# Moving the dense groups of a graph network's last layer between stages, with an edge product beside attention and deeper buffers

**Profiler page.** One profiled execution on the slowest core, in us unless ns is written; L12 is line 12 of the kernel. 1 busy time (PEld: TensorE's weight loads), 2 busy tenths in 40 slices (PEclk: granted clock), 3 DMA queues, 4 the chain that ended last, 5 costly groups with the idle time before them and its releaser, 6 DMA issues. The chain is left out here.

```text
span 2831.1 us, 62629 instructions
## 1 busy us (share of the span) xinstructions
PE 2274.0 (80%) x12841; PEld 1721.1 (61%) x12927; DVE 1969.9 (70%) x5149; ACT 1836.3 (65%) x7126; POOL 1706.6 (60%) x1802
## 2 busy tenths in 40 slices
PE   1599999999995656699977878897888869788886
PEld 1276666676664656455555678885666646555554
DVE  6689999999996888699975445554777823333333
ACT  0389999999994666555546657665777734444443
POOL 1177677677774777577724322225666557777776
PEclk9599999999997999799988999999999978898888
DMA  1078888888885777455521268885666622222221
GB/s 35 16 225 270 263 267 261 264 270 260 268 270 164 202 197 201 124 147 147 148 63 65 72 176 228 227 226 156 203 203 199 196 63 69 72 70 72 69 72 54
DMA packets 586428, 463.77 MB, mean 164 GB/s; under 512 B 104785, under 2 KB 482760, under 8 KB 586330
## 3 DMA queue, kind: packets, MB, share of 16 engines
q1 hardware_dynamic: 541992, 375.11, 43.5%
q0 software_dynamic: 43904, 87.26, 11.8%
q10 hardware_dynamic: 462, 0.60, 0.1%
HBM read 233.76 MB, written 231.34 MB: 164 GB/s over the span
## 5 line engine op out<-in xcount | busy, mean ns | idle before, releaser
L962 POOL DMA_INDIRECT dn_XD<-x,dn_ends x196 | 192.6, 983 | 156.5 <-DMA x_own<-dn_XD 106.9
L840 POOL DMA_INDIRECT gi_XS<-tab,gi_src_now x196 | 206.3, 1052 | 102.8 <-issue 58.5
L822 POOL DMA_INDIRECT gc_XS<-tab,gc_src_now x196 | 202.4, 1033 | 102.2 <-PE gc_bank L759 60.8
L962 POOL DMA_INDIRECT dn_XS<-x,dn_ends x196 | 203.4, 1038 | 98.5 <-DMA dn_ends<-ends_i 52.0
L1041 PE MATMUL dn_bank<-pair_mix,dn_YT 128*128 128x256 f32 x784 | 197.0, 395 | 60.4 <-DVE dn_YT L1146 60.4
L2165 POOL DMA_INDIRECT out<-gi_OUT,gi_now x196 | 207.2, 1057 | 59.7 <-issue 59.1
L877 ACT ACTIVATE dn_sp_square<-dn_Y 128x128 f32<-128x128 f32 x784 | 230.5, 303 | 2.0 <-DVE dn_Y L1177 1.8
L822 POOL DMA_INDIRECT s_XS<-tab,s_src_now x196 | 191.4, 977 | 56.2 <-issue 45.1
L822 POOL DMA_INDIRECT ga_XS<-tab,ga_src_now x196 | 186.2, 950 | 62.1 <-issue 56.7
L1041 PEld LDWEIGHTS dn_bank<-pair_mix,dn_YT 128*128 128x128 f32 x784 | 142.0, 191 | 98.6 <-DVE dn_YT L1146 83.1
L857 DVE TENSOR_TENSOR_SCAN gi_AG<-same,gi_AG,gi_MS 128x512 f32<-128x512 f32 (+1 forms) x48 | 61.7, 1285 | 199.8 <-ACT gi_MS L2262 199.8
(11 more groups left out here) (426 smaller groups left out, 8003.1 us busy)
## 6 DMA issues: line engine op xcount, KB each, us to landing
dn_X<-x SPq DMA_DIRECT2D x98, 256.0 KB
tab<-dn_X1R SPq DMA_DIRECT2D x98, 256.0 KB
tab<-dn_H1R SPq DMA_DIRECT2D x98, 256.0 KB
tab<-dn_X2R SPq DMA_DIRECT2D x98, 256.0 KB
tab<-dn_X3R SPq DMA_DIRECT2D x98, 256.0 KB
x_own<-dn_XD SPq DMA_DIRECT2D x98, 128.0 KB
tab<-dn_HR SPq DMA_DIRECT2D x98, 128.0 KB
s_XD<-tab SPq DMA_DIRECT2D x49, 256.0 KB
```

Of the source, the lines that this page charges most:

```text
L822: pool.indirect_dma_start(self.bufs[b][:, j * T:(j + 1) * T], None, self.table, bass.IndirectOffsetOnAxis(ap=self.now[b][:, j:j + 1], axis ...
L840: pool.indirect_dma_start(self.bufs[b][:, j * T:(j + 1) * T], None, self.table, bass.IndirectOffsetOnAxis(ap=self.now[b][:, j:j + 1], axis ...
L962: pool.indirect_dma_start(buf[b][:, j * T:(j + 1) * T], None, x, bass.IndirectOffsetOnAxis(ap=ends[b][:, j, which:which + 1], axis=0)).the ...
```

**Old kernel.**

| | before |
|---|---|
| median of 3 executions (us) | 2841.84 (2836.49 to 2842.34) |
| the profiled execution: time, span (us) | 2832.77, 2831.1 |
| busy over the span: PE, DVE, ACT, POOL | 80%, 70%, 65%, 60% |
| granted TensorE clock, mean | 0.931 |
| moved by DMA | 463.77 MB, 164 GB/s |
| first row of attention's, the combining, the gcn and the last stage (us) | 1429, 1630, 1930, 2269 |

**Reference program.**

```python
# layer 1: three relations, four heads; attention over the incoming edges and the node itself
score = leaky_relu(a_s[src] + a_d[dst]); ex = exp(score - smax[dst])
msg = (ex / denom[dst])[:, :, None] * h[src];  x = layernorm(x + sum of msg per dst + ...)
# layer 2 (gcn)
agg = segment_sum((x * norm)[src], dst);  x = layernorm(x + (agg * norm) @ W2 + b2)
# layer 3
e = (edge_attr_16 @ We1 + be1) @ We2 + be2
pooled = segment_sum(relu(e + x[src]), dst)
h = relu(bn(((1 + eps) * x + pooled) @ Wm1 + bm1)) @ Wm2 + bm2
x = layernorm(x + bn(h))
```

**Patch.** The dense groups leave attention and the combining stage. Gcn hosts the first 49 groups of 512 rows; a new stage between gcn and the last one (`last_gather`) hosts the other 49. This stage also gathers the source rows of the last layer, adds a prepared edge product and stores the sum to `messages`, which the last stage then loads in plain transfers. The edge product (16 features by the folded weight) runs beside attention and is stored to `tab[0]`. Gcn, the new and the last stage have four buffers at their transfers instead of two, and new orders on the engines. `hosted` and `TailInPsum` go.

```diff
-TAIL_FIRST, TAIL_SECOND = 25 * 512, 49 * 256
+TAIL_FIRST = 49 * 512
-def steps(eng, groups, lag, body):
+def steps(eng, groups, lag, body, ring=2):
...
+            return (g, g // ring, g % ring) if 0 <= g < groups else None
...
+class EdgeProduct:
...
+    def store(self, sp):
...
+        for g in range(self.groups):
+            sp.wait_ge(self.taken, g + 1)
+            sp.dma_start(self.k.tab[0][g * W:(g + 1) * W, :].rearrange("(p j) d -> p (j d)", j=G),
+                         self.out[g % 4][:, :]).then_inc(self.stored[g % 4], 16)
...
+    def on_pe(self, pe, count):
...
+                need(pe, self.copied, s - 1)
...
+                    last = self.nc.tensor.transpose(self.turn_banks[s % 2][0:self.A, j * T:(j + 1) * T],
+                                                    rows[:, j, :], self.k.ident[:, :])
...
+                need(pe, self.taken, n - 1)
...
+                    last = self.nc.tensor.matmul(self.product_banks[n % 2][:, at], self.turned_rows[n % 2][:, at],
+                                                 self.k.we[:, :], start=True, stop=True)
...
 attention:
-        tail = TailInPsum(kit, k, ctx, "att", psum[2:7], 0, TAIL_FIRST)
+        edges = EdgeProduct(kit, k, ctx, edge_attr, E, psum[2:4], psum[4:6])
+        AHEAD, BESIDE, LAST = (9, 4, 6), (7, 6), 2
...
+                edges.on_pe(pe, AHEAD[0])
...
+                for guests in AHEAD[1:] + BESIDE:
+                    edges.on_pe(pe, guests)
                     sc.pe_scan(pe)
...
 gat_combine:
-        tail = Tail(kit, k, ctx, "gbt", B[4:8], TAIL_FIRST, TAIL_FIRST + TAIL_SECOND, 2)
...
-                    (1, tail.turn(pe)), (2, tail.project(pe)), (3, product), (1, tail.hidden(pe)), (1, turn_d), (1, turn_v)]))
+                    (3, product), (1, turn_d), (1, turn_v)]))
...
 gcn:
-    LAG = 6
+    LAG = 7
+    RING = 4
...
-        tail = Tail(kit, k, ctx, "gct", B[2:6], TAIL_FIRST + TAIL_SECOND, k.N, G)
+        tail = Tail(kit, k, ctx, "gct", B[2:6], 0, TAIL_FIRST, G, RING)
...
-                    (1, tail.turn(pe)), (2, tail.project(pe)), (2, turn_s), (1, tail.hidden(pe)), (3, product)]))
+                    (2, tail.turn(pe)), (2, turn_s), (3, tail.project(pe)), (2, tail.hidden(pe)), (3, product)]), RING)
...
-                    (2, tail.add(dve)), (4, add_bias), (4, mix), (2, total), (3, tail.scale(dve)), (5, scale)]))
+                    (6, scale), (4, mix), (5, tail.scale(dve)), (2, total), (3, tail.add(dve)), (3, add_bias)]), RING)
...
+def last_gather(kit, k, out):
...
+    RING = 4
...
+                    (1, src_g.fed_stage(pool, lambda g, h, b: [(added, g + 1 - RING)]))]), RING)
...
+                    (0, src_g.feed(sp)), (0, tail.load(sp)), (1, load_e), (4, store), (LAG, tail.store(sp, out))]), RING)
...
+                    (2, tail.turn(pe)), (3, tail.project(pe)), (2, tail.hidden(pe))]), RING)
...
+                    (2, tail.copy_x(act)), (4, tail.spread(act)), (2, tail.relu(act, 0)), (2, tail.relu(act, 1))]), RING)
...
+                    nc.vector.tensor_tensor(SUM[b][:, :], XS[b][:, :], EW[b][:, :], ALU.add).then_inc(added, 1)
...
+                steps(dve, k.NG, LAG, lambda at: rounds(at, [(5, tail.scale(dve)), (3, add_e), (3, tail.add(dve))]), RING)
...
 gin:
-    LAG = 5
+    LAG = 8
+    RING = 4
...
-                    at, [(1, src_g.fed_stage(pool, lambda g, h, b: [(m_sum, g - 1)])), (LAG, put_rows)]))
+                steps(pool, k.NG, LAG, lambda at: rounds(at, [(LAG, put_rows)]), RING)
...
+                    (1, load_s), (1, load_x), (6, load_places)]), RING)
...
-                        nc.tensor.matmul(B[1][:, at], k.we[:, :], EAT[b][:, at], start=True, stop=False)
-                        last = nc.tensor.matmul(B[1][:, at], XS[b][:, at], k.ident[:, :], start=False, stop=True)
+                    turn(nc, k, B[1], XS[b], m_sum)
...
-                    (3, turn_x), (4, hidden), (3, message), (4, project), (1, turn_e)]))
+                    (5, hidden), (3, turn_x), (3, message), (5, project)]), RING)
...
-                    (4, relu_hidden(0, MA, ma_mul, ma)), (3, copy_x), (2, turned_e), (4, relu_hidden(1, MB, mb_mul, mb)),
-                    (3, relu_message), (4, spread)]))
+                    (5, relu_hidden(0, MA, ma_mul, ma)), (5, relu_hidden(1, MB, mb_mul, mb)), (6, spread), (3, copy_x),
+                    (3, relu_message)]), RING)
...
-                    at, [(3, bias_x), (3, total), (3, own), (4, add_x), (4, scale)]))
+                    at, [(6, add_x), (4, total), (4, own), (4, bias_x), (7, scale)]), RING)
```

More of the change, by code:

```diff
@@ L46, in at @@
             g = s - k
-            return (g, g // 2, g % 2) if 0 <= g < groups else None
+            return (g, g // ring, g % ring) if 0 <= g < groups else None
         return at
-    first = lag + 2 + (lag % 2)
-    pairs = (groups - 1 - first) // 2
-    if pairs < 2:
+    first = -(-(lag + 2) // ring) * ring
+    turns = (groups - 1 - first) // ring
+    if turns < 2:
         for s in range(groups + lag):
@@ L57, in steps @@
         body(fixed(s))
-    with eng.Fori(0, pairs) as i:
-        for u in range(2):
+    with eng.Fori(0, turns) as i:
+        for u in range(ring):
             def at(k, u=u):
                 c = first + u - k
-                return i * 2 + c, i + c // 2, c % 2
+                return i * ring + c, i + c // ring, c % ring
             body(at)
-    for s in range(first + 2 * pairs, groups + lag):
+    for s in range(first + ring * turns, groups + lag):
         body(fixed(s))
@@ L1238, with __init__ @@
 class Tail:
-    def __init__(self, kit, k, ctx, name, banks, first, end, n, add_in_sbuf=True):
+    def __init__(self, kit, k, ctx, name, banks, first, end, n, ring=2):
         self.kit, self.k, self.nc, self.n = kit, k, kit.nc, n
@@ L1246, in __init__, with bufs @@
         C = n * D
[L1248 to L1252, removed]
+        def bufs(what, n=2):
+            return [kit.sb(f"{name}_{what}{b}", [T, C], F32, ctx) for b in range(n)]
+        self.ring = ring
+        self.XT, self.MA, self.MB, self.Y = (bufs(w) for w in "XT MA MB Y".split())
+        self.X, self.OUT = bufs("X", ring), bufs("OUT", ring)
         self.t_bank, self.a_bank, self.b_bank, self.o_bank = (bank[:, 0:C] for bank in banks)
         self.norm = Spread(kit, ctx, f"{name}_sp", n)
-        self.x_in, self.stored = ([kit.sem(f"{name}_{w}{b}") for b in range(2)] for w in ("x_in", "stored"))
+        self.x_in, self.stored = ([kit.sem(f"{name}_{w}{b}") for b in range(ring)] for w in ("x_in", "stored"))
         self.turned, self.xt, self.a_mul, self.a, self.b_mul, self.b, self.out_mul, self.y, self.x4 = (
@@ L1265, in stage @@
         def stage(g, h, b):
-            need(sp, self.y, g - 1)
+            need(sp, self.y, g + 1 - self.ring)
             sp.dma_start(self.X[b][:, :], self.at(self.k.tab[3], g)).then_inc(self.x_in[b], 16)
@@ L1279, in finish @@
     def finish(self, eng):
-        for b in range(2):
+        for b in range(self.ring):
             if self.groups > b:
-                eng.wait_ge(self.stored[b], 16 * ((self.groups - b + 1) // 2))
+                eng.wait_ge(self.stored[b], 16 * ((self.groups - b + self.ring - 1) // self.ring))
     def turn(self, pe):
@@ L1376, in rstd @@
     def rstd(self, b):
[L1377 to L1452, removed]
-                at = slice(j * D, (j + 1) * D)
-                last = self.nc.scalar.activation(self.OUT[b][:, at], self.o_banks[b][:, at], ACT.Copy,
-                                                 scale=self.inv[b][:, j:j + 1])
-            last.then_inc(self.x4, 1)
-        return stage
@@ L1460, in hosted @@
-def hosted(tail, stages, duties):
-    for s in range(tail.groups + 3):
-        for place, (lag, stage) in enumerate(stages):
-            for duty in duties.get((s, place), ()):
-                duty()
-            g = s - lag
-            if 0 <= g < tail.groups:
-                stage(g, g // 2, g % 2)
+        return self.norm.rstd[b % 2][:, :].rearrange("p (j a) -> p j a", a=1).to_broadcast([T, self.n, D])
 def two_streams(eng, n1, n2, lag, body):
@@ L1776, in _, with __init__, load, load_last @@
                     (3, take), (2, subtract), (3, select([0, 1])), (1, flow_back), (3, select([2, 3]))]))
-def attention(kit, k, M, out):
+class EdgeProduct:
+    def __init__(self, kit, k, ctx, edge_attr, E, turn_banks, product_banks):
+        self.kit, self.k, self.nc, self.edge_attr, self.E = kit, k, kit.nc, edge_attr, E
+        self.A = edge_attr.shape[1]
+        self.groups = k.NG
+        self.PART = 8
+        self.full = k.NG - 1
+        self.rows = [kit.sb(f"ep_rows{b}", [T, self.PART, G, self.A], F32, ctx) for b in range(2)]
+        self.last_rows = kit.sb("ep_last_rows", [T, G, self.A], F32, ctx)
+        self.turned_rows = [kit.sb(f"ep_turned_rows{b}", [self.A, W], F32, ctx) for b in range(2)]
+        self.out = [kit.sb(f"ep_out{b}", [T, W], F32, ctx) for b in range(4)]
+        self.turn_banks, self.product_banks = turn_banks, product_banks
```

(243 more changed lines are left out.)

171 lines of the change are left out of this document (65 added, 106 removed).

**Predicted.** Each of the last four stages was taken to end by another limit: scan chain, TensorE and DMA, TensorE, GpSimd's transfers. Terms -56 - 50 - 17 + 68 = -55 us took 2842 to 2787 us, range 2725 to 2865.

**Effect.** The edit saved 5.1% of the run time.

The changed kernel takes 2694.03 us, median of 4 runs (2690.07 to 2697.16), against 2839.16 us before on the same chip: a ratio of 0.9492 (95% interval 0.9468 to 0.9516), 145 us less, and below the forecast range. Up to the end of attention's messages nothing moved (1429 us before, 1430 after).

The account below looks back on a forecast made before the run.

Parts of the forecast that it names:

- The combining stage: 50 us forecast: Combining stage: without half a dense group a step, about 250 us instead of 300, 50 less.
- a step without the half group at 4.7 to 5.0 us: Combining stage: its own 1 MB of traffic and products remain, 4.7 to 5.0 us a step instead of 5.9.
- Attention: 56 us forecast: Attention: DVE's chain of scans sets the end of the score work; some 145 us, 56 less.
- the waits of the scan chain to shrink by 25 us: Attention: small edge products replace dense groups on in-order TensorE, taking 25 us off the scan chain's waits.
- the work behind it to about 10 us: Attention: about 10 us for what follows the last multiplication; before, dense groups went on from 1586.6 to 1630.
- Gcn: 17 us forecast: Gcn: as many dense groups, TensorE busy for 285 of 339 us; about 322 us, 17 less.
- the four buffers take away waits: Gcn: the four buffers can only take away waits, 339 to about 322 us.
- The last stage: 68 us added by forecast: Last stage, bound by GpSimd's transfers (532 of 562 us), split into about 305 and 325 us: together 630, 68 added.
- floors: Split last stage: gather part can't go below 265 us, scatter part not below 267; filling, draining and TensorE add more.
- The forecast's way to a slower kernel: Both new parts at gcn's 339 us, gcn gaining nothing: end 1047 us against 901, kernel about 2882 us; slower: chance 0.20.

**Why the prediction had the direction right and the sizes of the stages wrong.**

The kernel became faster by 145 us mainly because 49 half groups of dense rows (256 each, without edges) left the combining stage, where they cost 131 us, all but 8 of them through the engines, beside a TensorE that was busy for 257 of 300 us. New lags and orders of the engines took another 42 us off gcn. The groups' new place, beside gathers that GpSimd must issue one by one, costs only 15 us. The forecast was 55 us less, 2787 us, with 2725 as the lower bound; 2694 lies below it. Three stages came out 133 us better than forecast together and attention 47 worse, so part of the miss is hidden by its opposite.

**The combining stage: 50 us forecast, 130 measured. This is the step that failed most.** The forecast put a step without the half group at 4.7 to 5.0 us, which amounts to moving the stage's own 1 MB a step at about the 214 GB/s that the profile before showed. That rate was what the slow steps asked for, not what DMA could do: after the change the stage moves 302 GB/s, and its 49 steps take 170 us with fill and drain, some 3.5 us each. Leaving the groups out of the kernel before gave 169 us; leaving out only their transfers gave 292 of 300 us. TensorE's busy time was the better guide: 257 us before, 153 after, 104 us less. Its waits for the groups (22 us in 240) went with them.

**Attention: 56 us forecast, 9 measured.** The forecast took the waits of the scan chain to shrink by 25 us and the work behind it to about 10 us, with "small" edge products beside it. Both steps failed. The products have 16 rows, but they are not short: TensorE was busy for 160 of 192 us at a granted clock of 0.52, close to its lower level of 1.2 GHz, and the chain's waits for TensorE grew from 31 to 40 us. Only its waits for GpSimd and ScalarE shrank, from 17 to 5 us. Edge products then ran for 34 us behind the chain's end. Before, under dense groups, the clock was 0.90. Without the edge product the stage takes 121 us; with it on 128 rows, 112 of them zero, 130 us at a clock of 0.82. So the product costs 71 us, and 62 of them go when its operands get 128 rows and the clock rises, with as many instructions as before. The rise of the clock is what counts there: transposes that the edit left alone went from 399 to 308 ns each, the products from 423 to 302, and the chain's waits for TensorE from 40 to 9 us. The forecast had no term for the clock. The Trainium skill, "TensorE: Matmul & The Clock Gate", section "Why this matters for your kernels", says that a single product with 32 rows takes the time of one with 128. The trace of the kernel before agrees where the two kinds alternate: in its last stage products with 16 rows took 330 ns on average and those with 128 rows 336.

```profile
L2224 PE MATMUL gi_bank<-ident,gi_XS 128*128 128x128 f32 x346 | 87.6, 336 | 0.0
L2223 PE MATMUL gi_bank<-gi_EAT,we 16*128 16x128 f32 x347 | 86.7, 330 | 0.0
```

**Gcn: 17 us forecast, 43 measured.** The forecast had the four buffers take away waits. That waits go was right: TensorE's time without work fell from 54 us to 22 of the stage, its busy time only from 285 to 274. The buffers alone don't do it: with four of them and the old lags and orders the stage takes 338 us, as before, and GpSimd still waits 40.7 us in 240 for TensorE to empty a gather buffer (56.4 in 280 before). With the new lags and orders that wait is almost gone (0.3 us in 230), and ScalarE waits less for TensorE's product of the dense groups (15.5 us in 230, against 51.3 in 280). The new lags can't run on two buffers, where a load would wait for work that waits for a later store, so the two parts of the change belong together; what other orders on two buffers would give is not shown.

**The last stage: 68 us added by forecast, 41 measured.** That GpSimd's list of transfers sets the pace of both parts held; the forecast took its times before as floors, 265 us for the gathers and 267 for the scatters, and added 40 and 58 us. The scatter part takes 328 us where 325 were forecast, in part by luck: 39 us are GpSimd's wait for VectorE's rows, 36 of them at the start, as the forecast had it with filling, but 25 are scatters that take 1187 ns each instead of 1057 (196 x 130 ns), which it had no term for and whose cause no run shows. The gather part takes 275 us where 305 were forecast, so 10 us and not 40 came on top of 265. And 265 is no floor: without the dense groups the part takes 260, since a gather then takes 983 ns and not the 1052 ns of before. The forecast's way to a slower kernel, both new parts at gcn's old pace, would have needed 339 us each. It was no empty worry: with two buffers in the gather part, and the same order on the engines, that part takes 386 us. Two buffers then went round once in 15.6 us (two groups of 7.8 us), with VectorE waiting 5.7 us a group for a store to land. That is longer than the 10.8 us that GpSimd needs to issue two groups of gathers (2 x 5.4 us, from its 265 us for 49); by this estimate four, at 21.6 us, leave room.

Attention and the combining stage without the dense groups give back 211 us in the kernel before (80 and 131). The changed kernel keeps 139 of them (9 and 130), gains 43 in gcn and pays 41 for the split of the last stage. The edge product beside attention, with its 71 us, is where the rest went.

**What to carry to other kernels.**

Place guest work by the engine that sets its host's pace: here 49 dense groups of 256 rows cost 131 us beside a TensorE that was busy for 257 of 300 us, and 49 of 512 rows cost 15 us beside a list of gathers on GpSimd. A transfer rate seen in a stage that something else holds back is no ceiling (214 GB/s became 302), so size such a stage by the busy time that leaves it (104 of the 130 us here). And look at the granted clock that the new work will get, not only at its count of products.

**What was not expected of the hardware.**

TensorE busy for 83% of a stage (160 of 192 us) was granted a clock of 0.52 while it worked on products of 16 rows; the same number of products on 128 rows, most of them zero, were granted 0.82, and the products took 302 ns instead of 423. In the last 35 us of edge products TensorE was busy for 34.4, and the clock was 0.50. The granted clock was 0.51 too where TensorE was nearly idle (22 of 121 us).
